# Turning and routing of late batches apart, a shared chunk inside the last attention slot, and the final loads on two queues

## The diff under test

The tables `TURNS` and `ROUTES` give the slot and the head of each turning and each routing. Batches 6 and 7 use bank B for both. The first shared piece moves into heads 13 and 15 of the last slot, into the banks that turning and routing have left; the banks of several later stages are renamed to suit. The picked rows are loaded one batch (two tiles) at a time, the first choices by SyncE's queue and the second choices by ScalarE's, there behind the last `keep_down`.

```diff
--- before.py
+++ after.py
@@ -39,7 +39,8 @@
 MOD_STEPS = (4, 6, 8)
 FIRST = 18
 GATHERS = 8
-PICKS = ((0, 2), (2, 4), (4, 8), (8, 12), (12, 16))
+TURNS = ((6, 10), (6, 13), (6, 15), (7, 1), (7, 3), (7, 8))
+ROUTES = ((6, 12), (6, 14), (7, 0), (7, 2), (7, 4), (7, 10))
 EPS = 1e-5
 HEAD = 4
 ROUTED = 6
@@ -194,9 +195,9 @@
         A, B, C = bank[5], bank[6], bank[7]
         MOD_ROWS = (A, C, C)
 
-        GATE_UP, DOWN, COUNTS, TABLE = (bank[0:2], (PV, B)), (A, C), bank[2], bank[3]
-
-        ROWS, GU, PROD, OUT = bank[0:2], bank[2:4], bank[4:6], bank[6:8]
+        GATE_UP, DOWN, COUNTS, TABLE = (SM, ST), (B, C), PV, A
+
+        ROWS, GU, PROD, OUT = bank[2:4], bank[0:2], bank[4:6], bank[6:8]
 
         def h2T(k, tokens):
 
@@ -255,7 +256,7 @@
         psRows, hbT_done, psGU, bsil_done = flag("psRows"), flag("hbT_done"), flag("psGU"), flag("bsil_done")
         hg_done, psProd, hgT_done, psOut, ob_done = flag("hg_done"), flag("psProd"), flag("hgT_done"), flag("psOut"), flag("ob_done")
         pads_done, wd_pads_done = flag("pads_done"), flag("wd_pads_done")
-        picked_in = [flag(f"picked_in{q}") for q in range(len(PICKS))]
+        picked_in = [flag(f"picked_in{q}") for q in range(BATCH)]
         wsel_known, diag_done, psSum = flag("wsel_known"), flag("diag_done"), flag("psSum")
         sum_step, result_done, stored_out = flag("sum_step"), flag("result_done"), flag("stored_out")
 
@@ -305,6 +306,13 @@
             if step < LEAD - FIRST:
                 return (FIRST + 2 * step, FIRST + 2 * step + 1)
             return (step + LEAD,) if step + LEAD < BATCH * HEADS else ()
+
+        def turned_bank(b):
+
+            return SM[0] if b < ROUTED else B
+
+        def routed_bank(b):
+            return SM[1] if b < ROUTED else B
 
         def gate_times_up(eng, j):
             c, m = j // 3, j % 3
@@ -314,6 +322,15 @@
                 eng.wait_ge(sg_mul, j)
             eng.tensor_tensor(sgT[c % 2][0:rows, m, :], sgT[c % 2][0:rows, m, :], sup[j % 2][0:rows, :], ALU.mult
                               ).then_inc(sg_mul, 1)
+
+        def load_picked(eng, choice):
+
+            for r in range(4):
+                eng.wait_ge(ob_out[r], 16 * ((BLOCKS - r + 3) // 4))
+            for b in range(BATCH):
+                at = 1 + choice * T + b * SEQ
+                eng.dma_start(picked[:, choice, b * TPB:(b + 1) * TPB, :],
+                              chosen[at:at + SEQ, :].rearrange("(t p) d -> p t d", p=P)).then_inc(picked_in[b], 16)
 
         def blocks(eng, body):
 
@@ -425,13 +442,7 @@
             sp.wait_ge(wd_pads_done, 1)
             for s in range(2):
                 sp.dma_start(wd[0:HALF, s], wd_d[:, s * HALF:(s + 1) * HALF, :].rearrange("e p n -> p e n")).then_inc(ffn_w_in, 16)
-            for r in range(4):
-                sp.wait_ge(ob_out[r], 16 * ((BLOCKS - r + 3) // 4))
-            for q, (first, last) in enumerate(PICKS):
-                for choice in range(2):
-                    at = 1 + choice * T
-                    sp.dma_start(picked[:, choice, first:last, :],
-                                 chosen[at + first * P:at + last * P, :].rearrange("(t p) d -> p t d", p=P)).then_inc(picked_in[q], 16)
+            load_picked(sp, 0)
 
 
         @block.tensor
@@ -567,11 +578,16 @@
                 pe.wait_ge(h2_done, b + 1)
                 if b == 0:
                     pe.wait_ge(max_done, BATCH * HEADS)
+                elif b < ROUTED:
+                    pe.wait_ge(h2T_done, b)
+                elif b == ROUTED:
+                    pe.wait_ge(v_done, BATCH)
                 else:
-                    pe.wait_ge(h2T_done, b)
+                    pe.wait_ge(r_evac, b)
                 for k in range(KC):
                     for t in range(TPB):
-                        mm = pe.transpose(SM[0][:, k * SEQ + t * P:k * SEQ + t * P + P], h2[:, b * TPB + t, k * P:k * P + P], ident[:])
+                        mm = pe.transpose(turned_bank(b)[:, k * SEQ + t * P:k * SEQ + t * P + P],
+                                          h2[:, b * TPB + t, k * P:k * P + P], ident[:])
                 mm.then_inc(psT2, 1)
 
             def router(b):
@@ -582,10 +598,32 @@
                 for t in range(TPB):
                     at = (b * TPB + t) * P
                     for k in range(KC):
-                        mm = pe.matmul(SM[1][:, t * 2 * EXPERTS:(t + 1) * 2 * EXPERTS], h2T(k, slice(at, at + P)),
+                        mm = pe.matmul(routed_bank(b)[:, t * 2 * EXPERTS:(t + 1) * 2 * EXPERTS], h2T(k, slice(at, at + P)),
                                        route_w[:, k, :], start=(k == 0), stop=(k == KC - 1))
                 mm.then_inc(ps_r, 1)
 
+
+            def gate_up(j, sides=(0, 1)):
+                c, m = j // 3, j % 3
+                rows = SHARED_ROWS[m]
+                pe.wait_ge(h2T_done, (c + 1) * CT // TPB)
+                if sides == (1,):
+                    pass
+                elif j == 0:
+                    pe.wait_ge(sgu_in, 16)
+                    pe.wait_ge(h2T_done, ROUTED)
+                    pe.wait_ge(r_evac, ROUTED)
+                elif j == 1:
+                    pe.wait_ge(exp_done, BATCH * HEADS)
+                else:
+                    pe.wait_ge(gu_evac, HEAD + 2 * (j - 1))
+                for side in sides:
+                    at = side * SHARED + m * P
+                    for k in range(KC):
+                        mm = pe.matmul(GATE_UP[j % 2][side][0:rows, :], sgu[:, k, at:at + rows],
+                                       h2T(k, slice(c * CHUNK, (c + 1) * CHUNK)), start=(k == 0), stop=(k == KC - 1))
+                if 1 in sides:
+                    mm.then_inc(ps_gu, 1)
 
             pe.wait_ge(ident_done, 1)
             for _ in range(WARM_UP):
@@ -674,42 +712,19 @@
                         weigh(b, 2)
                     if h == 14 and b + 3 < BATCH:
                         project_q(b + 3)
-                    if b == LAST - 1:
-                        if h in (12, 14):
-                            turn_second(h // 2 - 6)
-                        if h in (13, 15):
-                            router(h // 2 - 6)
-                    if b == LAST:
-                        if h in (0, 3, 7, 12):
-                            turn_second((0, 3, 7, 12).index(h) + 2)
-                        if h in (2, 5, 9, 13):
-                            router((2, 5, 9, 13).index(h) + 2)
+
+                    if (b, h) in TURNS:
+                        turn_second(TURNS.index((b, h)))
+                    if (b, h) in ROUTES:
+                        router(ROUTES.index((b, h)))
+                    if b == LAST and h in (13, 15):
+                        gate_up(0, sides=(h // 2 - 6,))
             weigh(LAST, 3)
-            def gate_up(j, sides=(0, 1)):
-                c, m = j // 3, j % 3
-                rows = SHARED_ROWS[m]
-                pe.wait_ge(h2T_done, (c + 1) * CT // TPB)
-                if sides == (1,):
-                    pass
-                elif j == 0:
-                    pe.wait_ge(exp_done, BATCH * HEADS)
-                elif j == 1:
-                    pe.wait_ge(pv_evac, 2 * BATCH)
-                    pe.wait_ge(v_done, BATCH)
-                else:
-                    pe.wait_ge(gu_evac, HEAD + 2 * (j - 1))
-                for side in sides:
-                    at = side * SHARED + m * P
-                    for k in range(KC):
-                        mm = pe.matmul(GATE_UP[j % 2][side][0:rows, :], sgu[:, k, at:at + rows],
-                                       h2T(k, slice(c * CHUNK, (c + 1) * CHUNK)), start=(k == 0), stop=(k == KC - 1))
-                if 1 in sides:
-                    mm.then_inc(ps_gu, 1)
-
+            gate_up(1, sides=(0,))
             def down(c):
                 pe.wait_ge(sg_mul, 3 * (c + 1))
                 if c == 0:
-                    pe.wait_ge(on_done, 2 * BATCH)
+                    pe.wait_ge(r_evac, BATCH)
                     pe.wait_ge(wo_evac, BATCH)
                 for half in range(2):
                     pe.wait_ge(z_evac, HEAD + 2 * (c - 1) + half + 1)
@@ -720,17 +735,14 @@
                                            sd[0:rows, m, :], start=(m == 0), stop=(m == 2))
                     mm.then_inc(ps_dn, 1)
 
-            pe.wait_ge(sgu_in, 16)
-            gate_up(0, sides=(0,))
             turn_output(LAST)
             turn_second(ROUTED)
-            gate_up(0, sides=(1,))
+            gate_up(1, sides=(1,))
             turn_back(LAST)
             router(ROUTED)
-            gate_up(1, sides=(0,))
+            gate_up(2, sides=(0,))
             project_out(LAST)
-            gate_up(1, sides=(1,))
-            gate_up(2)
+            gate_up(2, sides=(1,))
             gate_up(3)
             turn_second(LAST)
             router(LAST)
@@ -739,6 +751,8 @@
             down(0)
             gate_up(6)
 
+            pe.wait_ge(pv_evac, 2 * BATCH)
+            pe.wait_ge(on_done, 2 * BATCH)
             pe.wait_ge(masks_done, 2)
```

(29 more changed lines are left out.)

## What the kernel has to compute

```python
mod = (silu(c) @ wmod).reshape(8, 6, 1, 256)          # sa, ca, ga, sb, cb, gb; |ga|, |gb| at least 0.25
h = layernorm(x) * (1 + ca) + sa                       # x: 8 batches, 256 tokens, 256 wide
x = x + ga * attention(h)                              # 16 heads of 16, softmax, output projection
h = layernorm(x) * (1 + cb) + sb
scores = softmax(abs(h @ cls_w.T * silu(h @ gate_w.T)))            # 14 experts
idx = top_k(scores + extra_bias, 2)                    # two experts for each of 2048 tokens
w = (1 + scores * extra_scale)[idx]
y = sum(w[e] * ((silu(h @ wg[e].T) * (h @ wu[e].T)) @ wd[e].T) for e in idx)   # 176 wide
z = (silu(h @ sg.T) * (h @ su.T)) @ sd.T               # the shared expert, 352 wide
x = x + gb * (y + z)
```

## The kernel as it stood

| | |
|---|---|
| measured time, median of 3 | 444.27 us (443.56 to 445.73) |
| the profiled execution's own time | 446.8 us |
| its span | 444.9 us |
| TensorE matmul busy | 409.2 us (92%) |
| VectorE, ScalarE, GpSimd busy | 258.7, 172.1, 181.9 us |
| mean granted clock of TensorE | 0.946 |

### Its profile

How to read it: one execution, slowest core, us unless ns; L and a number is a source line. 1 busy time by engine, 2 the same in 40 slices (tenths; PEclk the granted TensorE clock), 3 DMA queues, 4 the chain that set the end, 5 groups by cost and what they waited for, 6 DMA issues and landing times.

```text
span 444.9 us, 7359 instructions
## 1 busy us (share of the span) xinstructions
PE 409.2 (92%) x2421; PEld 283.9 (64%) x2421; DVE 258.7 (58%) x566; ACT 172.1 (39%) x373; POOL 181.9 (41%) x198
## 2 busy tenths in 40 slices
PE   7958789799999998898989999999999999999876
PEld 7835554466666665556646465756777777777555
DVE  6647545677778668573554676843556555544323
ACT  2310335366656656574423342223434333322100
POOL 3130004204655435272000763172777777776200
PEclk9865879699999999999889999999999999999989
DMA  8497522281715354105900945642545554454394
GB/s 252 102 170 212 111 35 61 67 175 44 153 50 146 83 110 116 53 3 156 291 0 0 343 207 111 118 141 70 165 146 151 157 157 143 148 159 133 97 336 169
DMA packets 41465, 59.42 MB, mean 134 GB/s; under 512 B 5102, under 2 KB 35054, under 8 KB 41174
## 3 DMA queue, kind: packets, MB, share of 16 engines
q1 hardware_dynamic: 32534, 38.37, 33.8%
q0 software_dynamic: 5760, 17.70, 13.3%
q10 hardware_dynamic: 3136, 2.89, 2.0%
HBM read 33.87 MB, written 12.22 MB: 104 GB/s over the span
## 4 chain that ended last, share of the span: by engine, by line
PE 76%; DVE 13%; DMA 3%; issue 3%; SPq 2%; ACT 1%; POOL 1%; POOLq 0%; DVEq 0%; ACTq 0%
PE bank L777 12%; PE bank L792 9%; PE bank L704 8%; PE bank L461 7%; PE bank L498 7%; DVE mx L1075 6%; PE bank L534 5%; PE bank L562 4%; PE bank L719 4%; PE bank L486 3%; PE bank L828 3%; PE bank L785 2%; PE bank L767 2%; PE bank L520 2%; DMA wgu<-chosen 2%
## 5 line engine op out<-in xcount | busy, mean ns | idle before, releaser
L1075 DVE TENSOR_REDUCE mx<-bank 128x2 f32<-128x512 f32 x128 | 85.0, 684 | 49.0 <-PE bank L498 48.7
L882 ACT ACTIVATE probs<-bank 128x512 f32<-128x512 f32 x128 | 72.1, 597 | 56.0 <-PE bank L520 55.8
L498 PE MATMUL bank<-kst,qst 48*128 48x256 f32 x256 | 58.7, 343 | 17.7 <-DVE mx L1075 12.4
L498 PEld LDWEIGHTS bank<-kst,qst 48*128 48x128 f32 x256 | 38.3, 203 | 45.9 <-DVE mx L1075 22.7
L777 PE MATMUL bank<-wgu,hbT 128*128 x180 | 60.9, 461 | 0.0
L1492 POOL DMA_INDIRECT chosen<-ob,dest x45 | 44.9, 997 | 24.4 <-DVE ob L1362 13.4
L1484 POOL DMA_INDIRECT gathered<-h_rows,tok x45 | 44.5, 988 | 23.9 <-issue 13.4
L520 PE MATMUL bank<-qst,kst 50*128 50x256 f32 x256 | 51.8, 321 | 0.9 <-ACT probs L882 0.9
L792 PE MATMUL bank<-wd,hgT 96*128 x180 | 46.4, 380 | 0.6 <-DVE hgT L1352 0.6
L1332 DVE TENSOR_TENSOR hg<-bsil,bank 128x176 f32<-128x176 f32 x45 | 15.2, 338 | 51.4 <-ACT bsil L977 46.4
L792 PEld LDWEIGHTS bank<-wd,hgT 96*128 96x128 f32 x180 | 33.8, 189 | 12.9 <-issue 4.9
(11 more groups left out here) (185 smaller groups left out, 663.0 us busy)
## 6 DMA issues: line engine op xcount, KB each, us to landing
wgu<-in_wgu SPq DMA_DIRECT2D x2, 2464.0 KB
qst<-qk_hi SPq DMA_DIRECT2D x28, 128.0 KB, 3.1
kst<-qk_hi SPq DMA_DIRECT2D x28, 128.0 KB, 4.1
mod<-mod_scr SPq DMA_DIRECT2D x8, 384.0 KB, 3.9
wgu<-chosen SPq DMA_DIRECT2D x6, 512.0 KB, 9.1
wd<-in_wd SPq DMA_DIRECT2D x2, 1232.0 KB
h_rows<-h SPq DMA_DIRECT2D x8, 256.0 KB, 4.7
h_rows<-gates SPq DMA_DIRECT2D x8, 256.0 KB, 4.7
```

What stands on the lines that cost most here:

```text
L498: mm = pe.matmul(SM[e][:, qt * SEQ:(qt + 1) * SEQ], qst[b % STACKS][rows, pair, qt * P:qt * P + P], kst[b % STACKS][rows, pair, :], start= ...
L882: act.activation(probs[:, (g % 2) * 4 + j], ST[h % 2][:], ACT.Exp).then_inc(exp_done, 1)
L1075: dve.tensor_reduce(mx[b % 2][:, :, at], SM[e][:].rearrange("p (t k) -> p t k", t=TPB), AX.X, ALU.max).then_inc(max_done, 1)
```

## On the chip

The kernel now needs 1.7% more time.

The changed kernel took 453.62 us (median, 452.35 to 455.04) beside 445.0 us for the kernel before (443.56 to 446.21): a ratio of 1.0172, 95% interval 1.0133 to 1.0211, so some 7.7 us slower.

The account below looks back on a forecast made before the run. TensorE was taken to set the pace where the change acts. From 444.27 us, a net gain of 0.4 us in the last slot and 0.6 us in the tail gave 443.3 us, range 440.8 to 445.6.

Parts of the forecast that it names:

- The tail: Final picked-row loads: first pair near 425.7 us instead of 422.6, TensorE ending near 441.5 as before; 0.6 us gain allowed.
- The clock in the tail: Products on picked rows: eight pairs take 13.8 us, plus 2.0 us of half clock; 0.6 us gain if it dips less.
- The short waits of the last slot: TensorE's five waits in the last attention slot total 3.67 us; about 1.0 us was to stay, 2.7 us gained.
- The chunk ahead of the last projection: Two half chunks, 3.5 us, ahead of the last batch's projection, which still comes 2.7 + 2.4 - 3.5 = 1.6 us earlier.
- The half clock that the prediction counted on getting back: Last slot, around 220 us and at 229.21: two half-clock stretches cost 3.4 us, of which 2.4 us was to be regained.
- The idle stretch behind the projection: Behind the last batch's projection three half chunks replace five: about 3.6 us idle, perhaps costing 1.2 us of clock.
- The strongest way to be slower: Two long new idle stretches each bring 2 us more half clock, old dips staying: 447.0 us; chance of slower 0.13.

## Afterwards

### Why the prediction was wrong

The forecast was 443.3 us (440.8 to 445.6), a small gain; the kernel became some 7.7 us slower, ratio 1.0172 (1.0133 to 1.0211). The main cause is the split of the final loads over two queues, with the second queue starting behind ScalarE's last evictions: put alone into the kernel before, it cost 4.3 us (451.42 us, ratio 1.0097, 1.0058 to 1.0135), and with ScalarE's loads only issued ahead of those evictions the tail of the trace, from the last down products to the end, shrank from 33.0 to 24.6 us. The second cause is the shared chunk inside the last slot: with the old loads and that chunk put back behind the slot the kernel took 444.73 us (ratio 0.995), with the old loads and the chunk in the slot 453.14 us (ratio 1.0113, 1.0008 to 1.0218). That the first is the larger rests on the traces and not on the times, whose intervals overlap: of the 6.4 us between the two spans 4.34 are in the tail, and 2.5 from the start of the last slot to the tables, where the sum had a gain of 0.4 us. Some 3 us of the 453.14 are likely a second half-clock stretch that other kernels had too (its trace has 3.4 us more than before behind the tables, ahead of the tail).

1. **The tail (the step that failed most).** The prediction saw that ScalarE's queue could start only after its second eviction, and then gave its first load the 2.8 us that a load had taken on a quiet start: first rows at 425.7 us where the old loads had them at 422.6, so 4 us of idle time behind the last down products, and the end unchanged. (422.36 us, when it lets ScalarE start, and 2.8 us make 425.2; it doesn't say what the other 0.5 us are.) The idle time measured 7.19 us, 3.2 us more. The queue did start late, by 2.97 us, but its first load was in use 7.0 us after the first issue, where 3.7 us sufficed with both queues starting together. What differs is SyncE's 2 MB already on the way: the DMA engines were 99% busy from 424 to 431 us. The trace before held the warning: ScalarE's first two stores of 256 KB, issued from 425.47 us on while SyncE's loads kept the DMA engines as busy (329 GB/s from 424.4 to 429.2 us), took 6.4 us to land, where the median of all eight stores was 2.3 us. The page "DMA: Bandwidth & Descriptors" of the Trainium skill, under "Issuing engines are not separate DMA queues", says that transfers issued by either engine run on the same 16 DMA engines and interleave; the trace agrees, since ScalarE's first load was slow while 319 GB/s flowed. The same page, under "Queues, rings and completion order", says that a load's completion increment lands only after every earlier write of that DMA engine, across its queues. No run here separates that from plain sharing.

2. **The clock in the tail.** The prediction allowed 2.0 us of half clock, as before. The 64 products took 16.93 us, 3.1 us above their 13.8, and with TensorE kept at work during the wait 14.23 us: 2.7 us were the price of idling. In the tail as a whole 4.34 us were added where a gain of 0.6 us stood in the sum. This single term misses by 4.9 us: 3.2 by the late rows, 1.1 by the half clock beyond the 2.0 us allowed, and the 0.6 us of gain that did not come.

3. **The short waits of the last slot.** 2.7 us of 3.67 were to be saved; 1.42 us were (0.35 + 0.35 + 1.55 = 2.25 us remained). Spacing turning and routing apart did remove router waits, and the chunk filled the wait for the last exponentials. But the wait for the normalised attention output (On) grew from 0.48 to 1.55 us. VectorE's order shows why: moved by one head, the normalising of a later batch (0.73 us) and its two modulations (0.69 us each) came between the two halves of On, which began at 214.57 and 217.29 us. This is read from the trace; no run moved them back alone.

4. **The chunk ahead of the last projection.** The prediction priced it at 3.5 us and let the savings outweigh it by 1.6 us. They balanced: the last batch's turning came 52.29 us after a landmark at the slot's start, 52.31 us before. With the chunk back behind the slot it came after 49.91 us. The half clock that the prediction counted on getting back (2.4 us) failed less: where the slot of before had two half-clock stretches the changed kernel's had one, the later one, worth 1.7 us, being gone. But with only the loads new, and the slots of before, there was also just one, so this may be luck. The chunk had been useful work behind the projection, where TensorE had to wait for the tokens anyway; ahead of it, it delayed them.

5. **The idle stretch behind the projection.** Its length was foretold well (3.6 us; measured 3.56), but its clock was put at 1.2 us and cost 2.56 us (from the turning of the last batch's tokens to the first product of the routing tables 20.09 us, 17.53 us before). With 32 useless turns in its place, under the old loads, it was 17.53 us again at a clock of 1.00. The page "TensorE: Matmul & The Clock Gate" of the Trainium skill, in Part 1, has the idle engine fall to 1.2 GHz; the trace agrees, with 0.51 between 250 and 256 us.

6. **The strongest way to be slower.** The prediction named one half of the mechanism, two idle stretches that each bring a longer half clock, with 447.0 us, but kept it as the unlikely case and outside its range. What it lacked was the other half, the second queue's late landing.

The new loads alone and the reordered slots alone have ratios of 1.0097 and 1.0113; their excesses add to 2.1%, and the whole change has 1.7%, within the intervals. How much of a median belongs to each of the half-clock stretches that come and go from one execution to the next stays open.

### What to carry to other kernels

Here splitting loads that are consumed in pairs over two queues paid only with both queues starting together (a tail of 24.6 us, against 26.9 to 28.6 with one queue): with the starts 3 us apart (31.0 and 33.0 us) the first pair waited for the later queue, behind what the earlier one had put on the way. So look up what the second engine must finish before it can issue, and take the time to landing from a transfer that met the same traffic. And filler work is worth its place behind the start of a latency chain: moved ahead of it, the chunk delayed the chain by 2.4 us, and the hole it left behind cost another 2.6 to 4.2 us in clock.

### What the runs showed of the hardware that was not expected

A load of 256 KB on ScalarE's queue was in use 7.0 us after the queue's first issue behind 2 MB on SyncE's queue, though 3.7 us with both queues started together (6.2 us with the new loads alone); the earlier queue's loads in turn landed sooner than they did then. Median time to landing in the changed kernel, and below it in the run with ScalarE's loads issued first (issuer, count, KB each, us):

```profile
wgu<-chosen SPq DMA_DIRECT2D x8, 256.0 KB, 4.4
wgu<-chosen ACTq DMA_DIRECT2D x8, 256.0 KB, 8.5
```

```profile
wgu<-chosen SPq DMA_DIRECT2D x8, 256.0 KB, 7.2
wgu<-chosen ACTq DMA_DIRECT2D x8, 256.0 KB, 8.3
```

ScalarE's eight issues took 5.85 us in the changed kernel, SyncE's eight 4.03 us. And the half clock reached beyond its idle stretch: after 3.56 us of idle time the loss was 2.56 us in one execution, 2.82 in another and 4.23 in a third (17.53 us from turning to tables became 20.09, 20.35 and 21.76).
